# VectorE's small steps in a graph network's main loop placed among the cells' and low parts' one-hot columns

**Trace summary.** One profiled execution on the slowest core, in us unless ns is written; L12 is line 12 of the kernel. 1 busy time (PEld: TensorE's weight loads), 2 busy tenths in 40 slices (PEclk: granted clock), 3 DMA queues, 4 the chain that ended last, 5 costly groups with the idle time before them and its releaser, 6 DMA issues.

```text
span 2216.3 us, 53529 instructions
## 1 busy us (share of the span) xinstructions
PE 1870.1 (84%) x16237; PEld 1423.8 (64%) x16237; DVE 1477.6 (67%) x7387; ACT 1021.7 (46%) x2333; POOL 1542.1 (70%) x1588
## 2 busy tenths in 40 slices
PE   4599888888988888898988989888988888889776
PEld 3277666666666666666766666666666666666665
DVE  6587767666666766766776776766776767766621
ACT  5065544544544554554554545544544545544200
POOL 1777777777777777777777777777777777777001
PEclk9799999999998999999999999998999999999988
DMA  7345444444445445445445445445446446445993
GB/s 194 100 141 142 124 132 133 120 129 138 126 123 144 132 117 158 122 133 147 126 134 147 132 127 158 127 135 160 121 137 167 118 137 171 122 131 155 341 372 112
DMA packets 277666, 326.03 MB, mean 147 GB/s; under 512 B 157831, under 2 KB 214216, under 8 KB 277249
## 3 DMA queue, kind: packets, MB, share of 16 engines
q1 hardware_dynamic: 225018, 216.33, 32.4%
q0 software_dynamic: 51024, 105.73, 17.6%
q10 hardware_dynamic: 1332, 0.48, 0.1%
HBM read 275.83 MB, written 46.54 MB: 145 GB/s over the span
## 4 chain that ended last, share of the span: by engine, by line
POOL 62%; issue 21%; PE 8%; DMA 4%; DVE 2%; SPq 1%; POOLq 0%; ACT 0%; DVEq 0%; ACTq 0%
POOL work L529 62%; DMA work<-y_table,src_rows 3%; PE cell_banks L1417 2%; PE bank L1240 2%; DMA fields<-spare 1%; PE bank L1417 1%; PE cell_banks L1249 1%; PE bank L1450 1%; PE bank L1232 1%; PE bank L1262 1%; SPq L395 0%; POOLq L527 0%; PE bank L1353 0%; SPq L397 0%; DVE col_sums L997 0%
## 5 line engine op out<-in xcount | busy, mean ns | idle before, releaser
L529 POOL DMA_INDIRECT work<-y_table,src_rows x1563 | 1524.5, 975 | 524.4 <-issue 469.2
L1240 PE MATMUL bank<-work,wu_cat 128*128 128x512 f32 (+1 forms) x782 | 466.7, 681 | 236.3 <-DMA work<-y_table,src_rows 233.2
L706 DVE TENSOR_SCALAR cell_hot<-cell_key,cell_of 128x392 bf16<-128x392 f16 x2352 | 646.8, 328 | 19.4 <-PE cell_banks L1249 12.9
L1110 ACT ACTIVATE cells<-cell_banks 128x784 fp8e4<-128x784 f32 x392 | 323.1, 824 | 602.2 <-PE cell_banks L1249 602.2
L1232 PEld LDWEIGHTS bank<-wm_bot,work 128*128 128x128 f32 x3126 | 449.6, 207 | 207.4 <-issue 207.4
L1249 PE MATMUL cell_banks<-cell_hot,low_hot 128*128 128x392 bf16 x2352 | 481.9, 343 | 22.8 <-DVE low_hot L709 22.8
L709 DVE TENSOR_SCALAR low_hot<-iota_b,keys 128x128 bf16<-128x128 bf16 x2352 | 481.7, 274 | 0.0
L1232 PE MATMUL bank<-wm_bot,work 128*128 128x128 f32 x3126 | 449.7, 291 | 0.0
L1096 ACT ACTIVATE msgs<-bank 128x512 f32<-128x512 f32 x391 | 233.7, 598 | 445.2 <-PE bank L1240 443.2
L1262 PEld LDWEIGHTS bank<-hot,msgs 128*128 128x128 f32 x3126 | 408.3, 194 | 30.8 <-issue 5.8
L1262 PE MATMUL bank<-hot,msgs 128*128 128x48 f32 x3126 | 390.3, 268 | 1.4 <-DVE aggT L720 1.4
(11 more groups left out here) (244 smaller groups left out, 1186.6 us busy)
## 6 DMA issues: line engine op xcount, KB each, us to landing
work<-in_edges_T SPq DMA_DIRECT2D x195, 512.0 KB
adjacency<-cells SPq DMA_DIRECT2D x47, 784.0 KB
work<-y_table,src_rows POOLq DMA_INDIRECT x1563
keys<-fields SPq DMA_DIRECT2D x784, 4.5 KB
work<-adjacency SPq DMA_DIRECT2D x15, 784.0 KB, 9.9
aggT<-adjacency SPq DMA_DIRECT2D x9, 784.0 KB, 9.5
spare<-adjacency SPq DMA_DIRECT2D x9, 784.0 KB, 10.0
hT<-adjacency SPq DMA_DIRECT2D x8, 784.0 KB, 8.9
```

The costliest lines, as they stand in the source:

```text
L529: pool.indirect_dma_start(gathered[n][:, t, :], None, y_table[:, :], bass.IndirectOffsetOnAxis(ap=src_rows[:, q, n * GT + t:n * GT + t + 1 ...
L706: dve.tensor_scalar(cell_hot[:, w % HB, t, :], cell_key[:, :], cell_of[:, q, w, t:t + 1], None, ALU.is_equal)
L1110: act.activation(cells[:, q, :, 2 * p:2 * p + 2, :].rearrange("p a w d -> p w a d"), pair.rearrange("p w (a d) -> p w a d", d=SUB), ACT.Co ...
L1240: pe.matmul(pm[n % 2][:, 0:c * D], ident, gathered[n][:, 0:c, :].rearrange("p t f -> p (t f)"), start=False, stop=True).then_inc(joined, 1)
```

**Old kernel.**

- time, median of 3 runs: 2210.41 us (2209.68 to 2214.33)
- profiled execution: own time / span: 2217.97 us / 2216.3 us
- granted TensorE clock, mean: 0.932
- TensorE matmul busy: 1870.1 us (84%)
- VectorE busy: 1477.6 us (67%), 7387 instructions
- ScalarE busy: 1021.7 us (46%)
- GpSimd busy: 1542.1 us (70%), 1588 instructions
- DMA: 326.03 MB, 147 GB/s over the span

**Computes.**

```python
h = relu(layernorm(x))
# layer 0
msg = relu(concat([h[src], edge_attr]) @ W_msg + b_msg)          # one row for each edge
mean_msg = seg(msg, dst) / maximum(counts, 1)[:, None]
u = concat([h, mean_msg]) @ W_upd + b_upd
x = x + relu(layernorm(u) * gamma + beta + h)
# layer 1: two graph convolutions, with self loops added to src and dst
h = relu(layernorm(x))
def conv(h, W, b):
    n = dinv[src] * dinv[dst]                                     # dinv = 1 / sqrt(degree)
    return seg((h @ W)[src] * n[:, None], dst) + b
x = x + conv(relu(conv(h, W1, b1)), W2, b2)
```

**Modification.** A window's columns are emitted by two functions instead of one, and the order on VectorE is another. Before, a group had: place 0, six columns of the even window, place 1, `hot` of the next group, place 2, six columns of the odd window, place 3. After, it has: one `cell_hot` tile, place 0, two `cell_hot` tiles, place 1, three `low_hot` tiles, `hot`, one `cell_hot` tile of the odd window, place 2, two `cell_hot` tiles, three `low_hot` tiles, place 3. No instruction is added, left out or changed in shape.

```diff
-                def one_hots(k, q, w):
+                def cell_columns(k, q, w, ts):
 
                     at_least(dve, half_done, k * WINDOWS + (w + 1 - HB))
-                    for t in range(WK):
+                    for t in ts:
                         dve.tensor_scalar(cell_hot[:, w % HB, t, :], cell_key[:, :], cell_of[:, q, w, t:t + 1], None,
                                           ALU.is_equal)
+
+                def low_columns(k, q, w):
+
                     for t in range(WK):
                         last = dve.tensor_scalar(low_hot[:, w % HB, t, :], iota_b[:, :], keys[:, q, w, t, 2:3], None,
                                                  ALU.is_equal)
...
                     for n in range(NG):
+
+                        cell_columns(k, q, 2 * n, [0])
                         between(k, q, i, n, 0)
-                        one_hots(k, q, 2 * n)
+                        cell_columns(k, q, 2 * n, range(1, WK))
                         between(k, q, i, n, 1)
+                        low_columns(k, q, 2 * n)
                         if after(k, q, i, n):
                             edge_hots(*after(k, q, i, n))
+                        cell_columns(k, q, 2 * n + 1, [0])
                         between(k, q, i, n, 2)
-                        one_hots(k, q, 2 * n + 1)
+                        cell_columns(k, q, 2 * n + 1, range(1, WK))
+                        low_columns(k, q, 2 * n + 1)
                         between(k, q, i, n, 3)
```

**Predicted.** The prediction took GpSimd's row of gathers to bound the kernel, with 0 us on the path from VectorE's added slack and a small side effect: 2210.4 - 1 to 2 = 2209 us, range 2200 to 2218 us.

**After the run.** Slower: a run takes 0.6% more time than it did.

The kernel with the change takes 2225.49 us (median of 5, 2221.10 to 2227.11), the kernel before 2211.44 us (median of 5): the ratio is 1.006, with a 95% interval of 1.0047 to 1.0074. It is slower by 14 us, 0.6%.

A forecast was written before the change was run, and what follows sets the result against it.

The forecast's parts named there:

- What bounds the kernel: Steady loop: GpSimd's row of gathers, not VectorE, sets the time; 1563 x 1.275 us = 1993 us.
- No cost from VectorE's dependences: VectorE's dependent small steps: column tiles between them give only slack that nobody needs, 0 us on the path.
- what is left of the contention: Gathers beside column tiles: about 0.03 us each over the floor, 47 us in all; most of it stays.
- counter-case: Gathers: new order keeps column tiles in step with them, mean up 10 ns, 16 us, 2226 us; chance of slower 0.17.
- Shorter rows free the gathers: VectorE's column tiles: shorter unbroken rows may free a few ns for each gather; 2 ns would give 3 us.

**Why the prediction was wrong.**

**The main cause.** GpSimd's 1563 gathers set the loop, and in the new order VectorE's instructions lengthen them more: they take 1531.8 us in all, a mean of 980 ns, against 1524.5 us (975 ns) and 1519.2 us (972 ns) in two profiles of the old order. That is 7.3 to 12.6 us more, where the medians differ by 14 us (2211.44 to 2225.49 us). The idle time before the gathers did not change (524.2 against 524.4 and 524.6 us). Gathers with nothing of VectorE beside them take 943 to 946 ns on average in every kernel measured, and at most 962 ns; longer ones were seen only where VectorE works beside them. In ten profiled executions, with spans from 2203.6 to 2243.4 us, all but 687.7 to 694.2 us of the span is gathers. Over eight changed kernels the time followed the gathers within 4 us (median against that of the kernel before beside it; gathers' sum in one profiled execution against 1519.2 us):

| VectorE's order | time | gathers' sum | gathers' mean |
|---|---|---|---|
| old, memset ahead of each window's tiles | -11.0 us | -7.7 us | 967 ns |
| old, memset between its first two tiles | -7.8 us | -4.7 us | 969 ns |
| new, with the memset ahead | -3.8 us | -2.7 us | 970 ns |
| old, new order in groups 5 and 6 alone | +9.1 us | +7.9 us | 977 ns |
| old, only place 1 moved | +10.7 us | +6.7 us | 976 ns |
| old, only places 0 and 2 moved | +13.3 us | +15.5 us | 982 ns |
| new | +14.1 us | +12.6 us | 980 ns |
| old, low parts ahead of the cells' tiles | +39.3 us | +36.1 us | 995 ns |

The Trainium skill, "SBUF — State Buffer", section "Who interferes with whom", has a rule that bears on this: VectorE's `tensor_scalar` in its two-port mode and GpSimd contend for a shared pair of ports, and whoever comes first holds it for its whole instruction. The trace agrees on the conflict and on its going both ways (a `cell_hot` tile that starts 0.5 to 0.6 us into a gather takes 392 ns on average, and 313 ns when it starts in the first 0.4 us; both in the new order), but not on a gather that holds the ports throughout: tiles run inside its first 0.4 us undisturbed.

**What bounds the kernel: right.** The prediction put the loop on the row of gathers, 0.975 us and 0.30 us of pause each, with VectorE having slack. In the profile after, the gathers and the pauses are still the greatest part of the chain that ended last (58% and 19% of the span).

**No cost from VectorE's dependences: right, and worth nothing.** It said that tiles between dependent steps give VectorE slack that nobody needs. VectorE's longest wait, for ScalarE, rose from 176.4 us (173.0 us in the second profile) to 212.8 us in the 1600 us of the steady loop. No time came of it.

**The step that failed: what is left of the contention.** The prediction saw that gathers beside column tiles took up to 1.08 us where others take 0.94, summed the excess to 47 us, and then took it that the same number of tiles leaves most of it as it is, and that shorter unbroken rows of tiles free a few ns: 1 to 2 us less, 2209 us. (Its own 2 ns for each gather would have been 3 us.) The excess rose instead, by 7.3 to 12.6 us, a sixth to a quarter of that sum. Its counter-case had the right term and nearly the size: tiles in step with the gathers, 10 ns each, 16 us, 2226 us, where 5 to 8 ns were measured and 2225.49 us. No row gave those 10 ns, so their nearness is in part luck. The case got a chance of 0.17, as the number of tiles was taken for the measure of the conflict. That number is the same in the orders at -11, +14 and +39 us. The range, 2200 to 2218 us, took a side effect of 47 us as if it could move by a fifth at most.

**"Shorter rows free the gathers": wrong.** A memset that breaks each row of six tiles and one that leaves it whole made the kernel faster by 7.8 and by 11.0 us, and the broken rows of the new order made it slower. A break as such didn't lose time here; its own share is at most the 3 us between those two.

**Where the loss is.** An iteration has eight groups of four gathers. With the new order in groups 5 and 6 (counted from 0) alone the kernel was slower by 9.1 us, and the gathers of the last group, summed over 48 iterations, had 14.1 us above 944 ns each, as with the whole change (13.9 us), against 5.9 and 6.6 us in two profiles of the old order. Around there VectorE does the chained steps of the update (`u_sb`, `x_sb`, their statistics), before it stops to wait for ScalarE. In one stretch of the old order 0.44 us pass between two steps of `x_sb` with no tile, and in the new order a tile stands there. That such openings kept the gathers short is not shown, and two things speak against it. In that stretch the gather that starts in the opening has tiles beside it from 0.15 us on without a break and still takes 0.95 us, and the one ahead of it takes 1.08 us. And with the low parts first every small step stays at its place, and the kernel was slower by 39 us.

**What stays open.** Why this order meets the gathers at a worse moment, and which phase of tile and gather costs what, was not settled: the parts of the change cost 10.7 and 13.3 us alone and 14.1 us together, and the memset takes 11 us off the old order and 18 us off the new one. A kernel whose tiles don't meet the gathers at all was not tried. Each kernel has one profiled execution or two, and they don't lie at its median, so the 14 us can't be shared out to the us: the profiled spans differ by only 6.1 us (2219.5 against 2213.4 us in the second profile of the old order) where the gathers differ by 12.6 us. Nearly all of that discord lies behind the last gather, where the execution of the new order needs 155.6 us and that of the old one 161.7 us (159.5 us in its first profile). Whether the order does that, or the one execution, is not known.

**What to carry to other kernels.**

When an engine's row of instructions sets the time and another engine's instructions lengthen it, the order on the other engine is not free, even with a third of its time idle. Sum the excess of the bounding instructions over their floor, and let the range be as wide as a good part of that sum (47 us here, which eight changes of VectorE's instructions moved by -8 to +36 us). Sort the bounding instructions by what runs beside them at each phase. Try cheap shifts of the rhythm, such as a 59 ns memset or another order of two kinds of tile, on the chip; here the memset was worth 11 us, and filling an idle pause on the engine with slack was no gain.

**What the runs showed of the hardware.**

- Adding 784 memsets of 59 ns to VectorE (46 us of work) made the kernel 11 us faster.
- Swapping two kinds of tile in each row of six, with nothing else changed, cost 39 us: the gathers' mean went from 972 to 995 ns.
- A gather with nothing of VectorE beside it takes 943 to 946 ns; beside column tiles single ones took 1.41 us in the new order and up to 2.12 us with the low parts first. The idle time before the gathers stayed at 524.1 to 524.8 us in every kernel, some 0.30 us before most of them.
- Column tiles beside a gather don't always cost: in the old order one with tiles beside it from 0.15 us on took 0.95 us.
